# Two of 66 gathers per superstep replaced by row copies from SyncE and ScalarE in a graph layer kernel

## What was changed

Of the 66 tiles of each full superstep from the second on, two are no longer gathered by GpSimd: the last tile of group 9 is fetched by SyncE and the last tile of group 10 by ScalarE, row by row. For each row the queue loads the row's byte offset from SBUF into a register and issues a copy of 1 KB. The offsets are the source indices times 1024; they are made once on VectorE and kept in a table in DRAM, and each queue loads its 128 offsets at the head of a superstep. SyncE issues its 128 copies before the stores of the node tiles; ScalarE issues 64 at the head of the superstep, 32 after the first node tile and 32 after the second. The very last gather takes 42 rows in place of 128. Waits are renumbered to match.

```diff
+    SP_TILE = (SG - 2, GT - 1)
+    ACT_TILE = (SG - 1, GT - 1)
+    ROW_TILES = (SP_TILE, ACT_TILE)
+    ROW_B = 4 * D
+    LOADS = 32
...
+        gath_b = gath[:, :, :, :].bitcast(U8)
+        h_bytes = h_table.rearrange("n d -> (n d)").bitcast(U8)
...
+        def list_rows(eng, n, s):
+            eng.dma_start(row_now[n][0:1, :], row_table[bass.ds(s, 1), n * P:(n + 1) * P]).then_inc(s_rnow[n], 16)
+
+        def fetch_rows(eng, kind, n, p_from, p_to):
+            j, t = ROW_TILES[n]
+            for p0 in range(p_from, p_to, LOADS):
+                _, at = nc.values_load_multi_w_load_instructions(
+                    row_now[n][0:1, p0:p0 + LOADS], engines=[kind], min_val=0, max_val=(N - 1) * ROW_B,
+                    skip_runtime_bounds_check_because="the copy that uses it checks its own bounds")
+                for i in range(LOADS):
+                    p = p0 + i
+                    eng.dma_start(gath_b[p:p + 1, j, t, :],
+                                  h_bytes[bass.ds(at[i], ROW_B)].rearrange("(a e) -> a e", a=1)
+                                  ).then_inc(s_row[n], 16)
...
                 with sp.Fori(1, S_LAST) as s:
-                    sp_node_tiles(sp, s - 1, s * STEP - STEP, PAIR)
+                    list_rows(sp, 0, s)
+                    for q, rows in PAIR:
+                        sp_load_nt(sp, q, s * STEP - STEP + q * P, rows)
+                    hold(sp, s_rnow[0], s * 16)
+                    hold(sp, s_agg, s * SG - 1)
+                    fetch_rows(sp, mybir.EngineType.SP, 0, 0, P)
+                    for q, rows in PAIR:
+                        sp_store_nt(sp, q, s - 1, s * STEP - STEP + q * P, rows)
+                    for q, rows in PAIR:
+                        hold(sp, s_out[q], s * 16)
...
-                    for t in range(tiles_in(groups, j)):
-                        gather(h_table, gath[:, j, t, :], src_now[:, j * GT + t:j * GT + t + 1], s_gath[j])
+                    for t in range(pool_tiles(groups, j)):
+                        rows = REST_E if groups < SG and j == groups - 1 and t == LAST_T - 1 and REST_E else P
+                        c = j * GT + t
+                        gather(h_table, gath[0:rows, j, t, :], src_now[0:rows, c:c + 1], s_gath[j])
...
-                    hold(pe, s_gath[j], s * (16 * GT) + 16 * tiles)
+                    hold(pe, s_gath[j], gathered(groups, s, j))
+                    for n, (jr, _) in enumerate(ROW_TILES):
+                        if groups == SG and j == jr:
+                            hold(pe, s_row[n], s * (16 * P))
...
             def superstep(s, after):
+                list_rows(act, 1, s)
+                hold(act, s_rnow[1], s * 16)
+                fetch_rows(act, mybir.EngineType.Activation, 1, 0, P // 2)
                 for j in range(GT):
-                    hold(act, s_gath[j], (s + 1) * (16 * GT))
+                    hold(act, s_gath[j], gathered(SG, s, j))
                 stage(s + 1, 0, min(GT, after))
                 act_copy_h(act, 0, s - 1, P)
                 act_gelu(act, 0, s - 1, P)
                 act_affine(act, 0, s - 1, P)
+                fetch_rows(act, mybir.EngineType.Activation, 1, P // 2, P * 3 // 4)
                 act_copy_h(act, 1, s - 1, P)
                 act_gelu(act, 1, s - 1, P)
                 act_affine(act, 1, s - 1, P)
+                fetch_rows(act, mybir.EngineType.Activation, 1, P * 3 // 4, P)
                 if after > GT:
                     for j in range(GT, SG):
-                        hold(act, s_gath[j], (s + 1) * (16 * GT))
+                        hold(act, s_gath[j], gathered(SG, s, j))
                     stage(s + 1, GT, after)
                 shift(s)
```

More of the change, by code:

```diff
@@ L27 @@
 I32 = mybir.dt.int32
+U8 = mybir.dt.uint8
 ALU = mybir.AluOpType
@@ L60, in build_rgcn @@
     assert SETTLED_LAST == 1 and LAST_G > 3
+    SP_TILE = (SG - 2, GT - 1)
[3 more added lines that the diff above has]
+    LOADS = 32
+    assert LAST_G < SG
     EB = -(-NT // P)
@@ L78, in build_rgcn @@
     h_table = nc.dram_tensor("h_table", [N, D], F32, kind="Internal").ap()
+    row_table = nc.dram_tensor("row_table", [S_LAST, len(ROW_TILES) * P], I32, kind="Internal").ap()
     agg_table = nc.dram_tensor("agg_table", [AGG_ROWS, DB], F32, kind="Internal").ap()
@@ L148, in build_rgcn @@
         src_now = sb("src_now", [P, ST], I32)
+        row_at = sb("row_at", [S_LAST, len(ROW_TILES), P], I32)
+        row_now = [sb(f"row_now{n}", [1, P], I32) for n in range(len(ROW_TILES))]
         gath = sb("gath", [P, SG, GT, D])
+        gath_b = gath[:, :, :, :].bitcast(U8)
+        h_bytes = h_table.rearrange("n d -> (n d)").bitcast(U8)
         typ_is = sb("typ_is", [P, ST, NR])
@@ L231, in build_rgcn @@
         s_gath = [sem(f"s_gath{j}") for j in range(SG)]
+        s_rsrc = sem("s_rsrc")
+        s_rscale = sem("s_rscale")
+        s_rtab = sem("s_rtab")
+        s_rnow = [sem(f"s_rnow{n}") for n in range(len(ROW_TILES))]
+        s_row = [sem(f"s_row{n}") for n in range(len(ROW_TILES))]
         s_bn_g = sem("s_bn_g")
@@ L277, in tiles_in, with pool_tiles, gathered @@
             return LAST_T if groups < SG and j == groups - 1 else GT
+        def pool_tiles(groups, j):
+            return tiles_in(groups, j) - len([1 for jr, _ in ROW_TILES if groups == SG and j == jr])
+        def gathered(groups, s, j):
+            first = 16 * (GT - pool_tiles(SG, j))
+            return s * (16 * pool_tiles(SG, j)) + (first + 16 * pool_tiles(groups, j))
         def last_of(q):
@@ L361, in _ @@
                          comp.rearrange("r b -> (r b)").partition_broadcast(P)).then_inc(s_comp, 16)
+            for n, (j, t) in enumerate(ROW_TILES):
+                sp.dma_start(row_at[:, n, :], src[0:S_LAST * ST * P].rearrange("(s t e) -> s t e", t=ST, e=P)[
+                    :, j * GT + t, :]).then_inc(s_rsrc, 16)
             for c in range(3, NCHUNK):
@@ L369, in _ @@
                 sp.dma_start(to, what).then_inc(s_par, 16)
+            sp.wait_ge(s_rscale, 1)
+            sp.dma_start(row_table[:, :], row_at[:, :, :].rearrange("s n e -> s (n e)")).then_inc(s_rtab, 16)
             sp.wait_ge(s_flag, 1)
@@ L377, in _ @@
                 sp_load_nt(sp, REST, NPAIR * STEP, REST_N)
+                sp.wait_ge(s_rtab, 16)
                 with sp.Fori(1, S_LAST) as s:
-                    sp_node_tiles(sp, s - 1, s * STEP - STEP, PAIR)
+                    list_rows(sp, 0, s)
[8 more added lines that the diff above has]
+                        hold(sp, s_out[q], s * 16)
                 sp_node_tiles(sp, S_LAST - 1, (S_LAST - 1) * STEP, PAIR)
@@ L517, in acc_tile, with group @@
                 return lambda half, b: acc[:, half * NB + b, at:at + rows]
-            def group(s, j, tiles):
+            def group(s, j, groups):
                 g = s * SG + j
+                tiles = tiles_in(groups, j)
                 if isinstance(s, int) and s == 0:
@@ L539, in superstep @@
                 for j in range(groups):
-                    group(s, j, tiles_in(groups, j))
+                    group(s, j, groups)
                     if groups < SG and j == 0:
@@ L735, in _ @@
                 shift(0)
+                act.wait_ge(s_rtab, 16)
+                for i in range(XS):
+                    act.wait_ge(s_hd[i], 16 * len(range(i, NCHUNK, XS)))
+                act.wait_ge(s_hr, 16)
                 with act.Fori(1, S_LAST - 1) as s:
@@ L916, in set_flag, with scale_rows @@
                 nc.vector.tensor_scalar(flag_i[:, :], p_out[0][0:1, 0:1], float(P), None, ALU.is_ge).then_inc(s_flag, 1)
+            def scale_rows():
+                dve.wait_ge(s_rsrc, 16 * len(ROW_TILES))
+                nc.vector.tensor_scalar(row_at[:, :, :], row_at[:, :, :], float(ROW_B), None, ALU.mult).then_inc(s_rscale, 1)
             for c in range(NCHUNK):
@@ L930, in _ @@
                     copy_batches(ends[2] + 1, ends[3])
+                    scale_rows()
             scale_chunk(NCHUNK, bn_steps(NCHUNK) + 4)
```

## The computation

```python
h = jnp.maximum(_layernorm(x), 0.0)                  # x: 6250 x 256
W = jnp.einsum('rb,bio->rio', comp, basis)           # 8 relations from 4 bases
msgs = jnp.einsum('ni,rio->nro', h, W)[src, edge_types]
agg = jax.ops.segment_sum(msgs, dst, num_segments=6250)
g = jax.nn.gelu(agg + h @ loop_w + h_bias + h, approximate=False)
out = x + layernorm(g) * ln_gamma + ln_beta
```

## The kernel as it stood

| what | value |
|---|---|
| median of three runs (lowest, highest) | 2040.44 us (2040.11, 2042.45) |
| the profiled execution, first to last instruction (its span; no other time of it is given) | 2037.2 us |
| GpSimd busy | 1527.4 us, 75% |
| TensorE matmul busy | 1352.7 us, 66% |
| VectorE busy | 855.8 us, 42% |
| ScalarE busy | 346.4 us, 17% |
| mean granted TensorE clock | 0.795 |
| GpSimd's share of the chain that ended last, and "issue" | 63% and 22% |

### Its profile

One profiled execution on the slowest core, in us unless ns is written; L12 is line 12 of the kernel. 1 busy time (PEld: TensorE's weight loads), 2 busy tenths in 40 slices (PEclk: granted clock), 3 DMA queues, 4 the chain that ended last, 5 costly groups with the idle time before them and its releaser, 6 DMA issues.

```text
span 2037.2 us, 25292 instructions
## 1 busy us (share of the span) xinstructions
PE 1352.7 (66%) x7667; PEld 1240.0 (61%) x7667; DVE 855.8 (42%) x2484; ACT 346.4 (17%) x533; POOL 1527.4 (75%) x1634
## 2 busy tenths in 40 slices
PE   2477766757767576676776766757757667676677
PEld 1366656656666566565665665656656566566666
DVE  6875424244243343442533434334344253443433
ACT  5631101112011111110110201111111011021113
POOL 7777777777777777777777777777777777777774
PEclk7698878878788788787787877878778788788788
DMA  9634344343343443434434434344343443443433
GB/s 342 205 106 120 108 118 120 107 118 114 111 120 108 118 119 107 118 108 117 120 108 118 120 105 121 108 117 120 108 118 109 115 121 107 117 121 108 118 107 93
DMA packets 107811, 247.81 MB, mean 122 GB/s; under 512 B 28701, under 2 KB 54160, under 8 KB 107792
## 3 DMA queue, kind: packets, MB, share of 16 engines
q0 software_dynamic: 77376, 211.39, 36.1%
q1 hardware_dynamic: 29156, 29.81, 4.5%
q10 hardware_dynamic: 1260, 6.40, 0.8%
HBM read 234.68 MB, written 12.80 MB: 121 GB/s over the span
## 4 chain that ended last, share of the span: by engine, by line
POOL 63%; issue 22%; PE 10%; DMA 4%; POOLq 1%; DVE 0%; ACT 0%; DVEq 0%; ACTq 0%
POOL gath L427 63%; PE p_sum L531 8%; DMA gath<-h_table,src_now 4%; PE p_out L487 1%; PE p_out L480 0%; POOLq L272 0%; PE p_out L478 0%; POOLq L273 0%; DVE M L875 0%; DVEq L968 0%; POOLq L451 0%; ACT hT_nt L601 0%; DVE acc L1008 0%; ACT L609 0%; DVE here L864 0%
## 5 line engine op out<-in xcount | busy, mean ns | idle before, releaser
L427 POOL DMA_INDIRECT gath<-h_table,src_now x1546 | 1461.7, 945 | 471.0 <-issue 459.7
L531 PE MATMUL p_sum<-M,gath 128*128 128x128 f32 x6448 | 1028.6, 333 | 561.2 <-DMA gath<-h_table,src_now 444.6
L531 PEld LDWEIGHTS p_sum<-M,gath 128*128 128x128 f32 x6448 | 989.3, 245 | 604.8 <-issue 394.5
L962 DVE TENSOR_TENSOR acc<-acc,p_sum 128x256 f32 x269 | 113.2, 421 | 950.1 <-PE p_sum L531 948.7
L875 DVE TENSOR_TENSOR M<-here,p_wide 128x192 f32<-128x192 f32 x1076 | 308.9, 349 | 9.2
L487 PE MATMUL p_out<-basis_sb,acc 128*128 128x256 f32 (+1 forms) x784 | 204.8, 421 | 0.6 <-DVE acc L962 0.6
L487 PEld LDWEIGHTS p_out<-basis_sb,acc 128*128 128x128 f32 (+1 forms) x784 | 171.4, 219 | 31.7 <-DVE acc L962 0.8
L683 ACT CAST src_now<-srcT 128x36 int32 (+3 forms) x47 | 10.0, 212 | 822.9 <-DMA gath<-h_table,src_now 822.1
L864 DVE TENSOR_TENSOR here<-dloc,p_wide 128x192 f32<-128x192 f32 x269 | 93.6, 348 | 92.1 <-issue 92.1
L478 PE MATMUL p_out<-bias_sb,ones 1*128 1x256 f32 (+1 forms) x98 | 43.6, 532 | 84.8 <-ACT hT_nt L601 84.7
L607 ACT ACTIVATE z_nt<-z_nt 128x256 f32<-128x256 f32 (+1 forms) x49 | 20.4, 417 | 459.7 <-DVE z_nt L774 459.7
(11 more groups left out here) (95 smaller groups left out, 413.4 us busy)
## 6 DMA issues: line engine op xcount, KB each, us to landing
gath<-h_table,src_now POOLq DMA_INDIRECT x1546, 2.7
xc<-in_x SPq DMA_DIRECT2D x8, 768.0 KB, 10.3
h_table<-xc ACTq DMA_DIRECT2D x8, 768.0 KB, 7.7
x_nt<-in_x SPq DMA_DIRECT2D x48, 128.0 KB, 2.4
h_nt<-h_table SPq DMA_DIRECT2D x48, 128.0 KB, 3.1
out<-y_nt SPq DMA_DIRECT2D x48, 128.0 KB, 2.0
gath<-in_x,src_now POOLq DMA_INDIRECT x66, 6.1
basis_sb<-in_L_gnn_basis SPq DMA_DIRECT2D x1, 1024.0 KB, 14.3
```

The lines of the kernel that those rows point to most:

```text
L427: pool.indirect_dma_start(to, None, table, bass.IndirectOffsetOnAxis(ap=index, axis=0)).then_inc(semaphore, 16)
L531: last = nc.tensor.matmul(p_sum[j % MS][:, half * P:(half + 1) * P], gath[:, j, t, half * P:(half + 1) * P], M[:, j % MS, t, :, :].rearran ...
L962: nc.vector.tensor_tensor(window, window, p_sum[j % MS][:, 0:KB * WIN].rearrange("p (c w) -> p c w", c=KB), ALU.add).then_inc(s_flush, 1)
```

## On the chip

Run time went up by 23.6%.

The kernel became slower: 2521.73 us (median of four, 2518.39 to 2524.26) against 2040.28 us in the same runs, a ratio of 1.2359 with a 95% interval of 1.2342 to 1.2377. The loss is 481 us. The profiled execution spans 2516.6 us.

A forecast was written before the change was run, and what follows sets the result against it. The prediction took ScalarE's ring as the new bound: 45 us plus 128 rows at 0.5 us, 109 us against 80 us of GpSimd. Some 26 us times 23, 600 us more, gave about 2620 us, range 2200 to 3000 us.

The forecast's parts named there:

- The mechanism: ScalarE's row copies lie inside a serial ring, forecast at 109 us a superstep against 80 us of GpSimd; chance of slower 0.87.
- the rest of the ring: ScalarE's ring per superstep without the 128 rows: 45 us, from two rounds of 29 us and an estimated 16 us.
- GpSimd's part: GpSimd's gathers: two fewer in each of 23 supersteps, 2.5 us per superstep, 57 us in all, if GpSimd stays the limit.
- just about: SyncE's superstep: 64 us of issue plus about 20 us of waits for the stores, just about a superstep.
- The price of a row: One row copy with its register load on SyncE or ScalarE: estimated at 0.5 us.
- VectorE's 4.04 us at the head of a superstep: VectorE standing with nothing to wait for while loading eleven offsets; read as register loads of up to 0.37 us each.
- one round is 14.4 us from Gelu to Gelu, two 29 us: ScalarE's two node-tile rounds inside the ring, sized by the Gelu-to-Gelu distance: 29 us of the 45 us.
- The landing, last group, shift and list: The ring's part from the last rows landing to the list load: estimated at 16 us.
- The forecast of 23 equal steps: Whole kernel: each of 23 supersteps grows by some 26 us, 600 us more.
- At 0.29 us a row: Strongest way to a gain: a row under 0.29 us, ring under 80 us, 1983 us; faster by over 0.2% has chance 0.10.
- the low end of the range: Whole kernel: 2200 us, paired in the forecast with 0.36 us a row.

## Looking back

### Why the prediction was right

The kernel was forecast to lose 580 us, at 2620 us, and lost 481 us, at 2521.7 us. The mechanism was the forecast one, and two terms of its sum were off in opposite directions: the 128 rows by 14 us a superstep too much, the rest of the ring by 7 us too little. That the total came so near is partly luck. With the measured price of a row alone the sum gives about 2320 us, with the measured rest alone about 2820 us.

**The main cause.** ScalarE's row copies stand in a ring that closes once per superstep: last rows land, TensorE's last group, VectorE's sum, ScalarE's shift, list, 64 copies, then two node tiles with 32 copies after each. The ring takes 102.2 us, of which 49.8 us are the copies of 128 rows with their register loads, against 82.5 us that GpSimd's gathers took before. With ScalarE's tile given back to GpSimd and SyncE's copies kept, the kernel took 2009.9 us; with SyncE's given back and ScalarE's kept, 2519.9 us. So the loss comes with ScalarE's copies, and SyncE's have no part in it.

**GpSimd's part, right.** The forecast gain was 1.25 us for each gather taken off, as long as GpSimd is the limit. With SyncE's tile alone moved, the kernel gained 30.5 us where 23 x 1.25 us is 28.8 us. In the change as made the gain did not vanish into dearer gathers (945 ns before and after); it turned into waiting, since GpSimd was no longer the limit.

**SyncE, right.** It was forecast to fit "just about" into a superstep at 64 us of issue. It needed 48 us for the copies and fitted with room.

**The price of a row, too high.** 0.5 us was estimated: 0.45 us from copies of 128 rows with register addresses, and register loads that could take up to 0.37 us each. Measured, a copy of one row starts 0.335 us after the last (10.72 us for 32), and one instruction loads 32 registers in about 2.15 us, 0.07 us each, part of it covered by the step before. Together 0.39 us. VectorE's 4.04 us at the head of a superstep were read as the price of eleven register loads; 11 x 0.206 us of it, 2.3 us, are bounds checks of each loaded value (in the trace before, a register operation of 183 ns and an assertion of 23 ns), which the new loads skip, as the diff says. The load itself is one instruction there too, most often 2.5 us for eleven registers, so a price per register did not carry over. First the lines of VectorE before (ns, lowest/median/highest), then that of ScalarE after:

```profile
L968 DVEq FUSED_REGOPS  x269: 183/183/190, 74.5 to 1996.4; - x135
L968 DVEq SEQ_ASSERT  x269: 23/23/23, 74.7 to 1996.6; - x135
L968 DVEq TENSOR_LOAD <-offs_i x25: 614/2507/2540, 73.1 to 1994.6; - x25
...
L368 ACTq TENSOR_LOAD <-row_now x92: 2112/2150/2280, 130.4 to 2456.6; - x92
```

This term alone made the forecast ring 14 us too long.

**The rest of the ring, too low.** 45 us was estimated and 52.4 us measured. The step that was mis-sized was "one round is 14.4 us from Gelu to Gelu, two 29 us". That distance holds the end of the first tile and the start of the second, but the second tile's own end is longer. From ScalarE's first step of a tile (the copy of `hT_nt`) to the end of its last, the first tile took 16.1 us and the second 20.9 us, 37 us and not 29: between the second Gelu and its layer norm VectorE first prepares the coefficients of the next superstep, in the kernel after:

```profile
1017.50 0.70 DVE L918 TENSOR_TENSOR typ_is<-typT,p_wide 128x528 f32<-128x528 f32 x1
1018.23 2.55 DVE L924 TENSOR_TENSOR typ_comp<-typ_is,p_wide 128x528 f32<-128x528 f32 x4
1020.81 2.36 DVE L928 TENSOR_REDUCE p_wide<-typ_comp 128x264 f32<-128x2112 f32 x1
```

The trace before had this too, 22.1 us for the second tile (1057.99 to 1080.08), but there GpSimd's gathers set the pace. The landing, last group, shift and list were estimated at 16 us and took about 15.

So the superstep grew by 19.8 us and not by 26. The forecast of 23 equal steps was also not quite so: the first had been only 54.1 us long, thanks to GpSimd's lead, and became 101.4 us; this added 47 us where 26 were counted.

Three figures of the forecast do not follow from its own terms. 2040 us and 600 us are 2640 us and not 2620. At 0.29 us a row the ring takes 82 us; to fit under 80 us it needs 0.27. And 2200 us, the low end of the range, belongs to 0.35 us a row and not to 0.36. None of them changes which way the forecast went.

**What looked like a cause and was not.** GpSimd's waits for its staged indices rose to 494.8 us, about the size of the loss. Putting the staging ahead of the copies made the kernel slower (2599.4 us) and did not remove the waits. Leaving out the last 32 of ScalarE's 128 copies made them fall to 43.5 us, and the kernel took 2057.8 us; the second staging copy then came no earlier than it had with the staging first. An engine with slack has to wait somewhere; these waits only show where.

### What to carry to other kernels

ScalarE at 17% busy looked like free room, but its idle time lay between steps that other engines wait for, so the issue put there lengthened the round, and once the round was longer than the gathers, the kernel: with the last 32 of the 128 copies left out the round was 81.9 us and the kernel took 2057.8 us, with all of them 102.2 us and 2521.7 us. Those 32 cost 20 us a superstep, more than the 12.2 us that they take themselves, because TensorE's last group had to wait for them. SyncE, which nobody waited for until the end, took the same 128 copies for nothing. Before giving work to an idle engine, write down the ring that its instructions close, with everything that stops being hidden, and compare its length with the pace of the engine that is to be relieved. When two engines show new waits as large as the loss, give each the work back in turn: the one that sets the pace shows itself.

### What the runs showed of the hardware

The issue time of a copy hardly followed its size: in the trace after, a copy of 1 KB occupied ScalarE's or SyncE's queue for 229 ns, the register move before it 29 ns, and with the gaps copies followed each other every 0.335 us, while one of 128 KB with a register address had taken 0.33 to 0.38 us before, and the next had started 0.45 us after it. The two queues did not slow each other: ScalarE's 64 rows took 23.42 us with SyncE's copies beside it and 23.37 us without.

Loading registers from on-chip memory had no fixed price per register. 32 in one instruction took 2.15 us on ScalarE's queue, 0.07 us each. VectorE's eleven, in the trace before, took 1.3 us in every fourth superstep (1.32 us at 73.1, 1.29 us at 343.0, 1.30 us at 674.4) and 2.5 us in the three between (2.52, 2.54 and 2.50 us at 128.2, 182.6 and 263.1), 0.12 and 0.23 us each. The eleven offsets stand 44 bytes further on in each superstep, so their place within 16 bytes repeats every fourth time; that this is the reason fits the pattern, but no run tried it. The Trainium skill, in "Runtime: NRT & Kernel Launch", under "Instruction fetch mechanics", gives about 200 ns per register for loads from the chip's main memory even in bulk; the loads of 32, from another memory, cost a third of that, and VectorE's slower loads of eleven a little more than that.
